# Where an attention's outputs are normalised, and where the maxima behind its shifts are merged

**Profiler page.** How to read it: one execution, slowest core, us unless ns; L and a number is a source line. 1 busy time by engine, 2 the same in 40 slices (tenths; PEclk the granted TensorE clock), 3 DMA queues, 4 the chain that set the end, 5 groups by cost and what they waited for, 6 DMA issues and landing times. The chain is left out here.

```text
span 3292.2 us, 84635 instructions
## 1 busy us (share of the span) xinstructions
PE 2936.9 (89%) x34400; PEld 1352.8 (41%) x34400; DVE 2242.6 (68%) x5321; ACT 1690.5 (51%) x3028; POOL 1486.7 (45%) x1403
## 2 busy tenths in 40 slices
PE   4499998899979989998998988999999999859999
PEld 4254544445433433433433433433443343314444
DVE  8657655676538878788887887887877878602222
ACT  3222222212215777777777867878777777730000
POOL 1010011100114686786686677678678678640000
PEclk6699999999987999999999999999999999979999
DMA  5222222122150443443443443443344344255553
GB/s 230 80 63 67 88 81 84 52 81 87 58 144 17 91 97 88 94 104 85 95 100 75 98 94 75 101 92 87 91 92 101 90 91 101 61 146 198 201 201 135
DMA packets 203771, 330.45 MB, mean 100 GB/s; under 512 B 71936, under 2 KB 149760, under 8 KB 190848
## 3 DMA queue, kind: packets, MB, share of 16 engines
q1 hardware_dynamic: 184960, 207.67, 20.3%
q0 software_dynamic: 13824, 100.67, 15.2%
q10 hardware_dynamic: 4608, 16.78, 1.4%
HBM read 143.13 MB, written 80.22 MB: 68 GB/s over the span
## 5 line engine op out<-in xcount | busy, mean ns | idle before, releaser
L949 ACT ACTIVATE prob<-p_sc,exp_scale 128x512 f32<-128x512 f32 (+3 forms) x2560 | 1397.2, 634 | 438.3 <-PE p_sc L1050 426.2
L983 DVE TENSOR_REDUCE mpart<-p_max 128x1 f32<-128x512 f32 x1536 | 966.8, 683 | 148.9 <-PE p_max L1037 141.5
L1037 PE MATMUL p_max<-ks,qs 96*32 96x512 f16 (+3 forms) x10240 | 844.7, 361 | 94.8 <-DVE mpart L986 54.4
L1050 PE MATMUL p_sc<-qs,ks 98*32 98x512 f16 (+3 forms) x10240 | 833.2, 357 | 43.1 <-DMA qs<-mrows 40.2
L1065 PE MATMUL p_val<-prob,vs 128*32 128x512 f32 (+3 forms) x5120 | 605.9, 548 | 3.0 <-POOL prob L880 2.4
L986 DVE CUSTOM_DVE_ANT_0 p_max<-p_max,future 128x128 f32<-128x128 f32 (+3 forms) x1024 | 476.2, 515 | 130.6 <-PE p_max L1037 125.5
L1037 PEld LDWEIGHTS p_max<-ks,qs 96*32 96x32 f16 x10240 | 286.4, 97 | 530.3 <-DVE mpart L986 197.7
L901 POOL TENSOR_TENSOR psum<-prob 128x512 f32<-128x512 f32 x384 | 487.5, 1371 | 31.2 <-DMA total<-psum 19.3
L901 POOL TENSOR_TENSOR total<-prob 128x512 f32<-128x512 f32 x384 | 478.2, 1280 | 41.1 <-ACT prob L949 40.9
L1050 PEld LDWEIGHTS p_sc<-qs,ks 98*32 98x32 f16 x10240 | 286.0, 98 | 496.6 <-ACT prob L949 255.8
L403 POOL TENSOR_TENSOR z<-z,bias 128x512 f32<-128x512 f32 x64 | 83.4, 1303 | 796.6 <-ACT z L554 796.6
(11 more groups left out here) (87 smaller groups left out, 2081.2 us busy)
## 6 DMA issues: line engine op xcount, KB each, us to landing
total<-psum POOLq DMA_DIRECT2D x96, 1024.0 KB, 8.5
qs<-q_pairs SPq DMA_DIRECT2D x192, 128.0 KB, 4.1
xin<-in_x SPq DMA_DIRECT2D x32, 512.0 KB, 5.2
q_pairs<-pair SPq DMA_DIRECT2D x64, 256.0 KB, 2.6
gate<-gout SPq DMA_DIRECT2D x64, 256.0 KB, 2.0
rden<-sum_inverses SPq DMA_DIRECT2D x64, 256.0 KB
context_pairs<-cpair SPq DMA_DIRECT2D x64, 256.0 KB, 2.6
cx<-context_pairs SPq DMA_DIRECT2D x16, 1024.0 KB, 9.2
```

The costliest lines, as they stand in the source:

```text
L949: nc.scalar.activation(prob[:, step % P_GEN, h, o:TB], p_sc[n % S_BANKS][:, o:TB], ACT.Exp, scale=c["exp_scale"][:, 0:1]).then_inc(exp_don ...
L983: nc.vector.reduce_max(into, bank[:, 0:TB], AX.X).then_inc(max_taken, 1)
L1037: ins = nc.tensor.matmul(p_max[n % M_BANKS][w:w + DH, 0:width], qs[u][0:KD, qb, h, t * P + w:t * P + w + DH], ks[u][0:KD, cb * TB:cb * TB ...
L1050: ins = nc.tensor.matmul(p_sc[n % S_BANKS][w:w + DH, o:TB], ks[u][0:KS, kt * P + w:kt * P + w + DH], qs[u][0:KS, qb, h, o:TB], start=True, ...
```

**Old kernel.**

| | before |
|---|---|
| median of 3 runs | 3291.66 us (3287.09 to 3294.1) |
| the profiled execution, time | 3293.91 us |
| its span | 3292.2 us |
| its mean granted clock of TensorE | 0.937 of full speed |
| TensorE busy | 2936.9 us (89%) |
| VectorE busy | 2242.6 us (68%) |
| ScalarE busy | 1690.5 us (51%) |
| GpSimd busy | 1486.7 us (45%) |

**Reference program.**

```python
def reference(x, Wq, Wk, Wv, Wo, qw, sw, bias):
    xn = layernorm(x)
    q, k = rope(xn @ Wq.T), rope(xn @ Wk.T)        # 32 and 8 heads of 32
    v = xn @ Wv.T                                  # 8 heads of 32
    scores = einsum('bhgtd,bhkd->bhgtk', q, k) / sqrt(32)
    attn = softmax(where(causal, scores, lowest))
    s = einsum('bhgtk,bhkd->bhgtd', attn, v).reshape(b, t, 1024) @ Wo.T
    g = silu(xn @ (qw * sw).T + bias)
    return x + s * g
```

**Modification.** Four things change in the attention. The merged maxima of a block are written into the PSUM bank of that block's last maximum instead of SBUF, and the high and rest parts are made from there, one right behind the other; the bank is freed after them. The contexts and the sums go to DRAM as ScalarE copied them, as 32-bit values; the gathering, the inversion, the spreading and GpSimd's three operations are gone. The lead of the maxima goes from 88 to 118 tiles, and a group's buffers are loaded again after 3 tiles instead of 8. TENSOR_ORDER is another string with the same letters (not shown). In the output phase contexts and sums are loaded in units of one key head and 512 tokens; VectorE inverts the sums of a unit (128 x 512), multiplies, and subtracts the high part, which ScalarE makes. The units of the next block stand between the gating operations of the present one, and the loops over blocks are written out.

```diff
-SHIFT_STAGES = 4
-AFTER = {1: ("gather",), 3: ("invert",), 4: ("scatter", 0), 5: ("scatter", 1), 7: ("split",)}
-RELOAD_AT = max(AFTER) + 1
+SHIFT_STAGES = 2
+RELOAD_AT = 3
...
-MAX_AHEAD = 88
+MAX_AHEAD = 118
...
-                        if s[0] in AFTER:
-                            put(s[1], AFTER[s[0]][0], s[2], *AFTER[s[0]][1:])
+                        if s[0] == 1:
+                            put(s[1], "store", s[2])
...
 phase_b, SyncE:
-                    if kind == "gather":
...
-                        sp.dma_start(sums_in[:, :], sraw[0:P:DH, qb % 2, :]).then_inc(gathered, 16)
...
-                        sp.dma_start(rsum_dram[qb % 2, :, :], rsum[:, :]).then_inc(rsum_out, 16)
...
-                        sp.dma_start(rden[:, qb % 2, :], rsum_rows[qb % 2]).then_inc(spread[qb % 2], 16)
...
+                    if kind == "store":
+                        qb = s[0]
                         wait(sp, raw_done, g * 2 * NQB + 2 * (qb + 1))
...
+                        sp.dma_start(ctx_dram[g // B, :, col], craw[:, qb % 2, :]).then_inc(ctx_stored[qb % 2], 16)
+                        sp.dma_start(sum_dram[g // B, :, col], sraw[:, qb % 2, :]).then_inc(ctx_stored[qb % 2], 16)
...
 phase_b, GpSimd:
-                    if kind == "split":
...
-                        nc.gpsimd.tensor_tensor(raw, raw, rden[:, qb % 2, :], ALU.mult).then_inc(ctx_ready, 1)
...
-                        nc.gpsimd.tensor_copy(cpair[:, qb % 2, 0, :], raw).then_inc(ctx_ready, 1)
...
-                        nc.gpsimd.tensor_tensor(cpair[:, qb % 2, 1, :], raw, cpair[:, qb % 2, 0, :],
-                                                ALU.subtract).then_inc(ctx_ready, 1)
...
 phase_b, VectorE:
                         if stage == 0:
...
+                            bank = p_max[(g * N_M + last) % M_BANKS]
+                            full = bank[:, 0:G * TT]
+                            wait(dve, max_taken, g * N_M + last)
+                            wait(dve, last_found, m)
+                            nc.vector.reduce_max(full, mpart[:, qb % 2, :, 0:qb + 1], AX.X).then_inc(full_done, 1)
+                            wait(dve, full_done, m)
...
+                            nc.vector.tensor_scalar(mpair[:, 0, :], full, -1.0 / M_UNIT, None,
+                                                    ALU.mult).then_inc(high_done, 1)
+                            wait(dve, high_done, m)
+                            nc.vector.scalar_tensor_tensor(out=mpair[:, 1, :], in0=full, scalar=-1.0 / M_UNIT,
+                                                           in1=mpair[:, 0, :], op0=ALU.mult,
+                                                           op1=ALU.subtract).then_inc(max_taken, 1)
+                        if stage == 1:
...
                             nc.vector.transpose(mrows[:, qb % 2, :], mpair[:, :, :].rearrange("p r m -> p (r m)")
                                                 ).then_inc(shift_done, 1)
-                    if kind == "invert":
...
-                        nc.vector.reciprocal(rsum[:, :], sums_in[:, :]).then_inc(inverted, 1)
...
 phase_c, SyncE:
+            def load_unit(nb, g):
+
+                wait(sp, rest_done, (nb - 1) * HKV + g + 1)
+                col = slice(nb * TB, (nb + 1) * TB)
+                sp.dma_start(sraw[:, g, :], sum_dram[g, :, col]).then_inc(raw_in[g], 16)
+                sp.dma_start(craw[:, g, :], ctx_dram[g, :, col]).then_inc(raw_in[g], 16)
...
 phase_c, TensorE:
+                    wait(pe, gated, nb * PER + n + 1 - ACC)
                     order = [(a, b, g) for g in range(HKV) for a, b in ((0, 0), (0, 1), (1, 0))]
                     for m, (a, b, g) in enumerate(order):
+                        if n == 0 and (a, b) == (0, 0):
+                            pe.wait_ge(rest_done, nb * HKV + g + 1)
...
 phase_c, VectorE:
+            def scale_unit(nb, g):
+                k = nb * HKV + g
+                dve.wait_ge(raw_in[g], 32 * (nb + 1))
+                nc.vector.reciprocal(sraw[:, g, :], sraw[:, g, :]).then_inc(inverted, 1)
+                dve.wait_ge(inverted, k + 1)
+                nc.vector.tensor_tensor(craw[:, g, :], craw[:, g, :], sraw[:, g, :], ALU.mult).then_inc(scaled, 1)
+
+            def rest_unit(nb, g):
+                dve.wait_ge(high_done, nb * HKV + g + 1)
+                nc.vector.tensor_tensor(cx[:, nb % 2, 1, g, :], craw[:, g, :], cx[:, nb % 2, 0, g, :],
+                                        ALU.subtract).then_inc(rest_done, 1)
+
+            def units(nb, first, last):
+                for g in range(first, last):
+                    scale_unit(nb, g)
+                    if g:
+                        rest_unit(nb, g - 1)
+                if last == HKV:
+                    rest_unit(nb, HKV - 1)
+
+            units(0, 0, HKV)
+            for nb in range(NBLK):
                 for t in range(TT):
...
                     nc.vector.tensor_tensor(res[:, t, :], res[:, t, :], xin[:, t, :], ALU.add).then_inc(res_done, 1)
+                    if nb + 1 < NBLK:
+                        units(nb + 1, 2 * t, 2 * t + 2)
...
 phase_c, ScalarE:
+            def high_unit(nb, g):
+
+                wait(act, group_done, (nb - 1) * PER)
+                act.wait_ge(scaled, nb * HKV + g + 1)
+                nc.scalar.activation(cx[:, nb % 2, 0, g, :], craw[:, g, :], ACT.Copy).then_inc(high_done, 1)
```

More of the change, by code:

```diff
@@ L661 @@
 LOWEST = -3.3e38
-MAX_AHEAD = 88
+MAX_AHEAD = 118
 VALUES_BEHIND, SUMS_BEHIND = 0, 0
 TENSOR_ORDER = """
[L665 to L668, removed]
+SMSMMMSSSMSMSMMSVSMSSMSVSSMMSMSSVSSMSUSSMSMUSMSMSVUUMSMSMSMVMSMMSSMSUSMSMSMMSVSMMSMSMSVMSSSVSMSM
+SMSMSSVSMSMSMSUSMMSMSMSUSMMMSSVSSMVSSMMVSMUSMSMUUMSMSMMSMVSVSMSSMMSVSMSMSMSMSVSMSMMSSVSMSSVSMSMS
+MSVSSMSVSSMSMMSMSUMSMSMSMVSSMMSMVMSSMSMMUSMSMSUSMSSMMSUSMSMMSVSMUSMSSMMSMVMUMSMSSMVMSMMSSSMMSVMS
+MMVMSSMMSMSVMMSMVSMMSSMMSMVMSMSMMVMSMMVMMSSMSMVMSMSMVMSMVMMVMSMSMSVMMSMSVMMSMSVMSSUMMMVUUMUUUM
 """
@@ L731, in group_schedule, with phase_b @@
     return out
-def phase_b(nc, c, q_dram, k_dram, v_dram, ctx_dram, wo_pairs):
+def phase_b(nc, c, q_dram, k_dram, v_dram, ctx_dram, sum_dram, wo_pairs):
     sched = group_schedule()
@@ L740, in phase_b @@
     LOADS = 3 * NQB + 3 + 1
-    rsum_dram = nc.dram_tensor("sum_inverses", [2, P, G * TB // P], F32, kind="Internal").ap()
-    rsum_rows = [rsum_dram[s].rearrange("(h j) i -> h (j i)", h=G).unsqueeze(1).broadcast_to([G, DH, TB]) for s in range(2)]
     KD = 3 * DH
@@ L774, in phase_b @@
         max_scored, max_taken = sem("max_scored"), sem("max_taken")
+        last_found, full_done, high_done = sem("last_found"), sem("full_done"), sem("high_done")
         shift_done, rows_in = sem("shift_done"), [sem(f"rows_in{qb}") for qb in range(NQB)]
@@ L777, in phase_b @@
         values_done, tile_added, sums_done = sem("values_done"), sem("tile_added"), sem("sums_done")
-        raw_done, inverted, ctx_ready = sem("raw_done"), sem("inverted"), sem("ctx_ready")
-        gathered, rsum_out = sem("gathered"), sem("rsum_out")
+        raw_done = sem("raw_done")
         merged = [sem(f"merged{s}") for s in range(2)]
-        spread = [sem(f"spread{s}") for s in range(2)]
         ctx_stored = [sem(f"ctx_stored{s}") for s in range(2)]
@@ L826, in body @@
                         qb = s[0]
-                        wait(sp, shift_done, g * N_SHIFT + (qb + 1) * SHIFT_STAGES)
+                        wait(sp, shift_done, g * NQB + qb + 1)
                         for b in range(P // DH):
@@ L859, in _ @@
             for s in range(2):
-                sp.wait_ge(ctx_stored[s], 16 * (NGROUP * NQB // 2))
+                sp.wait_ge(ctx_stored[s], 32 * (NGROUP * NQB // 2))
         @block.gpsimd
@@ L955, in body @@
                         wait(act, values_done, g * N_V + step_of(qb, end) + 1)
-                        wait(act, ctx_ready, 3 * (n - 1))
+                        wait(act, ctx_stored[qb % 2], 32 * (n // 2))
                         nc.scalar.activation(craw[:, qb % 2, :], p_val[:, :], ACT.Copy).then_inc(raw_done, 1)
                         wait(act, sums_done, g * N_U + unit_of(qb, end) + 1)
-                        wait(act, gathered, 16 * (n - 1))
                         nc.scalar.activation(sraw[:, qb % 2, :], p_sum[:, :], ACT.Copy).then_inc(raw_done, 1)
@@ L969, in _ @@
                 nc.vector.memset(ks[u][KD:P, :], M_UNIT).then_inc(init_done, 1)
+            dve.wait_ge(init_done, B)
             dve.wait_ge(future_done, 2)
@@ L981, in body @@
                         into = mpart[:, qb % 2, h * TT + t, cb:cb + 1]
+                        last = cb == qb and (h, t) == (G - 1, TT - 1)
+                        taken = last_found if last else max_taken
                         if cb < qb:
@@ L987, in body @@
                                 out=bank[:, 0:width], in0=bank[:, 0:width], in1=future[:, TB - width:TB], scale=1.0,
-                                scalar=LOWEST, op0=ALU.add, op1=ALU.max, accum_out=into).then_inc(max_taken, 1)
```

(125 more changed lines are left out.)

26 lines of the change are left out of this document (removed).

**Estimate beforehand.** TensorE was taken to bound the attention, and VectorE's inversions to make the output phase slower: 3292 us - 100 (attention) + 136 (output phase) = about 3325 us, range 3200 to 3400 us.

**Effect.** Faster: a run takes 2.5% less time than it did.

The changed kernel takes 3207.5 us (median of 4 runs, 3203.7 to 3208.4) where the kernel before takes 3292.9 us: a ratio of 0.9754, 95% interval 0.9738 to 0.9769. It is 2.5% faster; the forecast was 1% slower.

What follows compares the result with a forecast made beforehand.

Steps and rivals of the forecast that it cites:

- The merge in PSUM: Attention: VectorE's 16-element high-shift operation, 1461 ns on average, stops waiting for GpSimd once its input is in PSUM.
- The normalisation taken out of the attention: Attention: GpSimd loses 3 us of work per normalisation; no time of its own in the sum.
- The longer lead: Attention: the larger lead of the maxima covers TensorE's waits for shift rows, 40.2 us; no time of its own.
- The sum of the attention: Attention: 75 us of waits gone, 35 us of clock regained, longer start costs about 10 us; some 100 us gained.
- The output phase: Output phase: a block takes 58 us against 41.5; seven blocks lose 116 us, the first some 20; 136 us lost.
- The rival of the prediction: Output phase: a full reciprocal takes 0.8 us, TensorE still bounds it, kernel near 3185 us; chance of faster 0.35.

**Why the prediction was wrong.**

The main cause of the gain is that TensorE no longer waits in the attention. In the kernel before it was idle for 134 of 1690 us there and ran at a mean granted clock of 0.96; in the changed kernel it is busy for 99.4% at full clock, and the attention ends 197 us earlier, of which the output phase gives 107 us back. Of the sources of its waits, the one that the prediction left at nothing is the round trip of the sums through DMA, VectorE and GpSimd: with the other two parts in place, leaving it out alone ended the attention 207 us earlier. Three parts of the change had to come together for it: with the merged maxima put back into SBUF the changed kernel took 3325 us (1.014 of the kernel before), with the old order and lead 3279 us (0.999), and with the normalisation kept in the attention and the old output phase 3331 us (1.015). Each time the gain was lost whole. What a part is worth depends on the others: with the other parts in place, the end of the attention moves by 112 us with the merge, 78 us with order and lead and 234 us with the normalisation; put in first, the merge alone made the kernel 29 us slower, order and lead (with the early loads) on top of that another 21 us, and the normalisation's removal (with the early loads) moved the end of the attention by 136 us where order and lead were the old ones.

- **The merge in PSUM (right on the operation, wrong on its worth).** The prediction said that VectorE's 16-element operation on SBUF waits for GpSimd's additions and would stop waiting with its input in PSUM. It went from 1461 ns on average to 174 ns in all 64 cases; put back into SBUF in the changed kernel, it and the next one took 1237 and 906 ns on average, and TensorE waited 79.8 us for them. The Trainium skill, "SBUF — State Buffer", section "Who interferes with whom", says that VectorE and GpSimd share a pair of ports under an exclusive lock, which an operation with a scalar can need and one with two SBUF inputs needs against GpSimd's reads. These two durations against 174 ns agree. But the merge alone, in the kernel before, made that kernel 0.85% slower (3310 against 3281 us): the waits for maxima and shift rows fell from 75 and 40 us to 20 and 12 us, and waits for GpSimd's merges and masks, which rose from 31 and 2 us to 110 and 45 us, took their place.
- **The normalisation taken out of the attention (the step that failed).** The prediction booked it as "GpSimd loses 3 us per normalisation", as work, and gave it no time of its own; the gain was to come from the merge and the lead. It is the other way round: without this part, merge, order and lead gained nothing (3331 us against 3281 us for the kernel before), and it is not GpSimd's work that counts. With the merge in PSUM and the new order, but the normalisation as before, VectorE stood still until the sums were gathered and GpSimd until the inverses were spread (54 and 93 us between 1140 and 2700 us), and TensorE waited 92 us for masks and 49 us for maxima in that stretch. With only that round trip left out, and GpSimd's operations kept, these two waits of TensorE fell to 14 and 4 us, the attention ended 207 us earlier, and the kernel took 3114 us instead of 3331 us. Both engines work through their operations in order: what waits for a transfer holds up the masks and maxima behind it. In the profile before the signs were there, in the waits of the other engines (GpSimd 201 us for the inverses, 172 of them between 1140 and 2830 us; VectorE 117 us for the sums, 47 of them in that stretch and 37 in one wait at the attention's end), and the prediction did not count them; TensorE's own waits named GpSimd's masks for only 2.4 us.
- **The longer lead (the wait right, the cause half shown).** The prediction said that it covers the shift rows, and gave it no time of its own. Their wait fell from 40.2 us to nothing, and came back at 65.4 us with the old order and lead together; undoing them moved the end of the attention by 78 us.
- **The sum of the attention (the mis-sized term).** The prediction counted 75 us of waits gone, 35 us of clock and 10 us lost at the start: 100 us. It was 197 us. In the middle of the attention TensorE's idle time fell from 134 us (of 1690) to 9 us (of 1450), some 125 us for the same work instead of 75. The lost clock came back whole, not by half: a recorded multiplication of TensorE took 59.3 ns of its busy time on average instead of 61.8 ns, which over the 25168 of the 1690 us is 64 us instead of 35 (an estimate from the two stretches). The start did cost: the first exponential comes at 1034.7 us instead of 1018.8 us.
- **The output phase (the mechanism right, a little too dear).** The prediction took the reciprocal at 3.3 to 4.1 us by extrapolating from 16 elements, a unit at 5.3 us, a block at 58 us instead of 41.5 us, and 136 us in all. Measured: 3.35 us, 4.6 us, and 54.8 us per block (in the chain that ended last, TensorE's unbroken products of the second and of the seventh block start at 2828.4 and 3102.4 us, five blocks apart). Seven blocks lose 93 us, and the first gating operation comes 46.9 us after the end of the attention instead of 34.6 us: 105 of the 107 us. With the inversion cut to 16 of the 512 columns the stretch after the attention was 365 us, against 366 us before, and the kernel took 3100 us. VectorE's inversion of whole tiles thus costs all that the output phase lost. The rival of the prediction, a full reciprocal of 0.8 us and a kernel of 3185 us, came near the measured 3207.5 us by luck: the reciprocal took 3.35 us and the output phase did pay, and the larger gain of the attention outweighed it.

What stays open: whether VectorE's wait for the gathered sums or GpSimd's wait for the spread ones does more of the harm, and whether a share belongs to the three transfers themselves or to SyncE's waits before it issues them, which went with the round trip; whether the order string or the lead carries the 78 us; and, with the maxima back in SBUF, how much of the 112 us came from the PSUM bank that was still held until the rest part was made. The early loads were not undone by themselves.

**What to carry to other kernels.**

When the busiest engine waits for several others in turn, removing one wait can move the time to the next one; count what the other engines stand still for, above all engines that work in order and wait for transfers ahead of work that somebody needs. Here the last part to be put in paid most: the merge in PSUM cost 29 us as the only part and shortened the attention by 112 us as the last one, with the clock back at 1.00. And count an inversion together with the way to it: 16 elements per partition took 0.25 us and 512 took 3.35 us, but the round trip to the small form cost the attention 207 us, and the full width, which needs none, cost the next phase 107 us because it made VectorE the limit there.

**What the runs showed of the hardware.**

A reciprocal on VectorE took 246 ns for 16 elements per partition and 3345 ns for 512, on average 6.25 ns for each element beyond the first 16 ((3345 - 246) / 496), while a product of 512 elements took 692 ns in all. The Trainium skill, "VectorE: DVE Perf Modes", section "First, the fixed hardware budget", calls the reciprocal an iterative division. That it took 4.8 times as long as a product of the same size agrees.

Two operations that read 16 elements took 174 ns each with their merged input in PSUM, and 1237 and 906 ns on average with it in SBUF; there the 61 cases of the first that took more than 0.4 us all ran beside an operation of GpSimd, and the 3 others did not. In the kernel before, the second of them, placed later behind a maximum, took 251 ns on average, and the first took up to 5.7 us, until GpSimd's additions were over.

With the merge in PSUM and the new order, but the normalisation as before, TensorE's granted clock was 1.00 in the 26 us before a stop of 8.1 us and 0.85 over the 14 us after it. In the changed kernel, whose waits in the middle of the attention are at most 0.3 us each, it stayed at 1.00 over 1450 us.
